# Two-term float32r q and k, with two heads on the array's two row halves, in an attention and mixture-of-experts layer

## The edit

q and k are split into two float32r terms each. Three products of terms are stacked, so a head takes 48 partitions (and two for the maximum), and two heads share the 128 partitions: one on rows 0 to 63, one on rows 64 to 127. Units S and B become P: a row-maximum score of one group on one half of the rows, and a turned score of another group on the other half, issued next to each other, with the sides swapped from unit to unit. The causal mask is added by two matmuls with 64 rows each. All stacks pass through DRAM (nothing is placed straight from SBUF), part of the first spills and loads are issued by ScalarE's queue, GpSimd makes no third term, PV1 comes behind PV0 by one group, and the maxima move by two transfers.

```diff
-TERM_PARTS = [(0, 0), (0, 1), (0, 2), (1, 0), (1, 1), (2, 0)]
+TERM_PARTS = [(0, 0), (0, 1), (1, 0)]
 TERMS = len(TERM_PARTS)
 SPILLS = TERMS * 2 * 16
-LOADS = 2 * 16
+LOADS = 4 * 16
 KS = TERMS * HS
-KM = KS + 3
+KM = KS + 2
+SIDE = P // 2
+PAIR = (0, 2, 1, 3)
 VW = HS + 1
...
-    "LX B0 S0 B1 B2 PV2 B3 S1 M MM V0 LR V1 S2 S3 S4 LD XS B4 "
-    "PV0 B5 B6 OT S5 S6 B7 S7 B8 Q0 QL0 Q1 QS0 QL1 C QS1 XB B9 S8 K0 LW KL0 K1 S9 KS0 PV1 KL1",
-    "B0 KS1 S0 B1 B2 S1 YT0 PV2 M MM YT1 LD S2 B3 S3 B4 OT S4 B5 "
-    "B6 PV0 S5 B7 S6 B8 S7 B9 S8 S9 WO0 WO1 ST LW PV1",
-    "B0 B1 PV2 M MM B2 RV S0 S1 B3 LD OT LN B4 S2 B5 S3 S4 PV0 "
-    "S5 B6 S6 LW B7 XN0 XN1 B8 S7 B9 S8 S9 R0 R1 PV1",
-    "B0 M B1 MM PV2 S0 B2 S1 B3 RK LD OT S2 S3 LW SC0 B4 B5 PV0 B6 B7 S4 S5 S6 S7 B8 SC1 B9 S8 SC2 S9 PV1 SC3",
+    "LX P0 P1 PV1 PV2 M MM V0 LR P2 V1 P3 LD XS P4 OT P5 PV0 P6 Q0 P7 Q1 QS0 C P8 QS1 XB K0 P9 LW K1 KS0 KS1",
+    "P0 P1 PV1 PV2 M MM YT0 P2 YT1 LD P3 OT P4 P5 PV0 P6 WO0 P7 WO1 ST P8 P9 LW",
+    "P0 P1 PV1 PV2 M MM RV P2 P3 LD OT LN P4 P5 PV0 P6 LW XN0 XN1 P7 P8 P9 R0 R1",
+    "P0 P1 PV1 PV2 M MM P2 RK P3 LD OT LW SC0 P4 P5 PV0 P6 SC1 P7 SC2 P8 P9 SC3",
 ]
 ORDER_LAST = [
-    "S0 S1 B0 B1 M S2 B2 PV2 B3 MM V0 LR LD V1 S3 B4 OT PV0 S4 "
-    "XB YT0 S5 B5 YT1 B6 B7 S6 B8 S7 B9 S8 S9 WO0 WO1 PV1 ST LW",
-    "B0 B1 M B2 S0 MM DW B3 S1 PV2 RV S2 S3 LN B4 S4 B5 PV0 OT "
-    "S5 B6 S6 B7 B8 XN0 XN1 S7 S8 S9 LW B9 R0 PV1 R1",
-    "B0 M B1 B2 MM DW PV2 B3 RK B4 OT B5 SC0 B6 SC1 B7 SC2 B8 PV0 LW B9 SC3 PV1",
-    "LW TE B0 B1 LT PV2 DW B2 B3 OT B4 B5 PV0 B6 B7 B8 B9 PV1",
+    "P0 P1 PV1 PV2 M MM V0 LR LD P2 V1 P3 OT P4 XB YT0 P5 PV0 YT1 P6 P7 P8 P9 WO0 WO1 ST LW",
+    "P0 P1 PV1 PV2 M MM DW P2 RV P3 LN P4 OT P5 PV0 P6 XN0 XN1 P7 P8 P9 LW R0 R1",
+    "B0 B1 PV1 PV2 M MM DW B2 B3 RK B4 OT B5 SC0 PV0 B6 SC1 B7 SC2 B8 LW B9 SC3",
+    "LW TE B0 B1 LT PV1 PV2 DW B2 B3 OT B4 B5 PV0 B6 B7 B8 B9",
 ]
...
-PROLOGUE = (items("W1 W0 XS W2 C Q0 QL0 DQ0 K0 KL0 DK0 W3 Q1 QL1 DQ1 K1 DK1 KL1 W4 V0 V1 QS1 KS1 PL2", -3)
-            + items("S0 S1 S2 S3 S4 S5 S6 S7 S8 S9", -2) + items("S0 S1 M MM PL3 S2 S3 S4 S5 S6 S7 S8 S9", -1))
-
-
-EPILOGUE = items("PV2 F00 OT LR DW XB F10 YT0 YT1 F01 WO0 WO1 ST F11 RV LN F21 F02 "
+WEIGHT_ORDER = (0, 1, 2, 3, 4)
+PROLOGUE = (items("W0 W1 XS W2 C Q0 QS0 K0 KS0 W3 Q1 K1 W4 PL0 PL1 V0 V1 QS1 KS1 PL2", -3)
+            + items("S0 S1 S2 S3 S4 S5 S6 S7 S8 S9", -2) + items("S0 S1 S2 M MM PL3 S3 S4 S5 S6 S7 S8 S9", -1))
+
+
...
-    qk_dram = nc.dram_tensor("qk_stacks", [NB, 2, NG, HS, TERMS, GH * T], BF16, kind="Internal").ap()
+    qk_dram = nc.dram_tensor("qk_stacks", [NB, 2, NG, HS, 2, TERMS, 2 * T], F32, kind="Internal").ap()
...
+        def wait_part(engine, p, i, m, bn, unit, b, per):
+
+            if p == 0:
+                engine.wait_ge(high_ready[m], bn * 2 + i + 1)
+            else:
+                wait_read(engine, unit, b, per)
+            apart(engine)
+
+        def spill_parts(engine, i, m, bn, unit, b, per):
+
+            for p in range(2):
+                wait_part(engine, p, i, m, bn, unit, b, per)
+                for term, of in enumerate(TERM_PARTS):
+                    if of[i] == p:
+                        dst = qk_dram[bass.ds(bn, 1), i, m * NG // CC:(m + 1) * NG // CC, :, :, term, :]
+                        engine.dma_start(dst.rearrange("o g d r (h t) -> (o g d r) h t", h=2), parts[i][:, p, m, :])\
+                            .then_inc(parts_out[m], 16)
+
+        def load_stack(engine, i, bn, g):
+
+            for side in range(2):
+                src = qk_dram[bass.ds(bn, 1), i, g, :, side].rearrange("o d s x -> (o d) s x")
+                dst = (q_stack, k_stack)[i][side * SIDE:side * SIDE + KS, 2 * g:2 * g + 2, :]
+                engine.dma_start(dst.rearrange("k h t -> k (h t)"), src).then_inc(stack_in[g], 16)
+
...
-                dst = q_stack[KS:KM, g4 * GH:(g4 + 1) * GH, :].rearrange("s h (k p) -> s (h k) p", p=P)
-                sp.dma_start(dst, maxT[:]).then_inc(max_in[g % 2], 16)
+                for side in range(2):
+                    rows = q_stack[side * SIDE + KS:side * SIDE + KM, 2 * g4:2 * g4 + 2, :]
+                    sp.dma_start(rows.rearrange("s h (k p) -> s (h k) p", p=P), maxT[side * P // 8:(side + 1) * P // 8, :])\
+                        .then_inc(max_in[g % 2], 16)
...
-                    elif name in ("DQ", "DK"):
-                        place_terms(int(name == "DK"), u)
+                        if not (order is PROLOGUE and (name, u) == ("KS", 0)):
+                            spill_parts(sp, int(name == "KS"), u, projected(b, g), split[name[0], u], b, per)
                     elif name == "PL":
-                        sp.wait_ge(parts_out[u // (NG // CC)], spilled(u // (NG // CC), 1))
-                        load_stacks(0, u)
+                        sp.wait_ge(parts_out[u * CC // NG], SPILLS)
+                        apart(sp)
+                        for i in range(1 if u * CC // NG == 0 else 2):
+                            load_stack(sp, i, 0, u)
...
-                    elif name == "S":
+                    elif name in ("S", "B", "P"):
                         g4 = (g + 2) % NG
-                        if u == 0:
+                        takes, turns = name != "B", name != "S"
+                        if takes and u == 0:
                             bs = b if g + 2 < NG else b + 1
-                            pe.wait_ge(stack_in[g4], stacked(g4, bs + 1))
-
-                        def scores(dst, h, qt):
-
-                            hh_ = g4 * GH + h
+                            pe.wait_ge(stack_in[g4], (bs + 1) * LOADS)
+                            apart(pe)
+                        if turns and u == 0 and first and g == 0:
+                            pe.wait_ge(stack_ones, 2 * 16)
+                            apart(pe)
+                            pe.wait_ge(weights_in, 2 * 16)
+                            apart(pe)
+                        if turns and u == 0:
+                            pe.wait_ge(max_in[g % 2], b * 64 + g // 2 * 32 + 32)
+                            apart(pe)
+                        if turns:
+                            wait(pe, exp_done, G * BANKS + u - 1)
+                        side = u % 2
+                        low, high = side * SIDE, (1 - side) * SIDE
+
+                        def score(qt, at, j=0):
+
                             w = (qt + 1) * P
-                            nc.tensor.matmul(dst[:, 0:w], q_stack[0:KS, hh_, qt * P:w], k_stack[0:KS, hh_, 0:w],
-                                             start=True, stop=False)
-                            return nc.tensor.matmul(dst[:, qt * P:w], ident_b[:], causal[:], start=False, stop=True)
-
-                        if u < 2:
-                            for j in range(2):
-                                last = scores(pa[:, s, j * 2 * P:(j + 1) * 2 * P], 2 * u + j, 1)
-                        elif u < 6:
-                            scores(pa[:, s, 0:3 * P], u - 2, 2)
-                            last = scores(pa[:, s, 3 * P:T], u - 2, 0)
+                            h4 = 2 * g4 + (PAIR[u % 4] % 2 if u < 8 else j)
+                            nc.tensor.matmul(pa[:, s, at:at + w], q_stack[high:high + KS, h4, qt * P:w].bitcast(F32R),
+                                             k_stack[high:high + KS, h4, 0:w].bitcast(F32R),
+                                             start=(at == 0), stop=False)
+
+                        def turned(kt, at, j=0):
+
+                            h4 = 2 * g + (PAIR[u % 4] % 2 if u < 8 else j)
+                            w = T - kt * P
+                            return nc.tensor.matmul(pb[:, u % 2, at:at + w],
+                                                    k_stack[low:low + KM, h4, kt * P:(kt + 1) * P].bitcast(F32R),
+                                                    q_stack[low:low + KM, h4, kt * P:T].bitcast(F32R),
+                                                    start=True, stop=True)
+
+                        if u < 4:
+                            if takes:
+                                score(2, 0)
+                            if turns:
+                                turned(0, 0).then_inc(scores_ready, 1)
+                            if takes:
+                                score(0, 3 * P)
+                            later = slice(2 * P, T)
+                        elif u < 8:
+                            if turns:
+                                turned(1, 0)
+                            if takes:
+                                score(3, 0)
+                            if turns:
+                                turned(3, 3 * P).then_inc(scores_ready, 1)
+                            later = slice(3 * P, T)
                         else:
-                            last = scores(pa[:, s, :], u - 6, 3)
+                            if turns:
+                                turned(2, 0, 0)
+                            if takes:
+                                score(1, 0, 0)
```

(194 more changed lines are left out.)

7 lines of the change are left out of this document (3 added, 4 removed).

## The computation

```python
def _L0_attn_ref(x, Wq, Wc, Wk, Wv, Wo, bo):        # x is 4 x 512 x 256, 16 heads of 16
    q = x @ Wq
    c_latent = x @ Wc                               # 128 wide
    k = c_latent @ Wk
    v = c_latent @ Wv
    ...
    scores = jnp.einsum('bhqd,bhkd->bhqk', q, k) * scale
    scores = jnp.where(causal, scores, jnp.finfo(scores.dtype).min)
    attn = jax.nn.softmax(scores, axis=-1)
    y = jnp.einsum('bhqk,bhkd->bhqd', attn, v)
    ...
    return y @ Wo + bo
...
x = _layernorm(x + attention(x), axis=-1)
x = _layernorm(x + ffn(x), axis=-1)                 # ffn: 8 experts, the best one of each token, times its sigmoid
```

## Baseline

| | us |
|---|---|
| median of 3 runs | 426.81 (426.56 to 427.2) |
| the profiled execution's own time | 424.43 |
| span of the profile | 422.6 |
| TensorE busy | 361.5 (86%) |
| VectorE busy | 258.7 (61%) |
| ScalarE busy | 170.2 (40%) |
| GpSimd busy | 141.1 (33%) |

### One profiled run, no edit

How to read it: one execution, slowest core, us unless ns; L and a number is a source line. 1 busy time by engine, 2 the same in 40 slices (tenths; PEclk the granted TensorE clock), 3 DMA queues, 4 the chain that set the end, 5 groups by cost and what they waited for, 6 DMA issues and landing times.

```text
span 422.6 us, 8396 instructions
## 1 busy us (share of the span) xinstructions
PE 361.5 (86%) x2290; PEld 219.9 (52%) x2291; DVE 258.7 (61%) x705; ACT 170.2 (40%) x329; POOL 141.1 (33%) x196
## 2 busy tenths in 40 slices
PE   1755698799987899888999997999789999999991
PEld 1533354345644665556657542566446666656661
DVE  4587359377796787787897974267633443434442
ACT  2210356357563557553655666524122222222120
POOL 2220243122642136722164235214422322333323
PEclk9986599699999799988999979999999999999998
DMA  5134627734565545467256444802411111110100
GB/s 154 52 109 145 196 75 228 226 100 152 182 198 170 177 133 188 151 205 217 59 174 176 152 144 142 262 24 86 135 52 33 29 37 50 47 46 27 40 7 0
DMA packets 37967, 50.47 MB, mean 119 GB/s; under 512 B 5424, under 2 KB 29107, under 8 KB 37939
## 3 DMA queue, kind: packets, MB, share of 16 engines
q1 hardware_dynamic: 35456, 45.47, 35.1%
q0 software_dynamic: 1872, 4.22, 2.8%
q10 hardware_dynamic: 611, 0.44, 0.3%
HBM read 31.88 MB, written 17.33 MB: 116 GB/s over the span
## 4 chain that ended last, share of the span: by engine, by line
PE 62%; SPq 18%; DMA 6%; issue 5%; ACT 4%; POOL 2%; DVE 2%; POOLq 0%; ACTq 0%; DVEq 0%
PE pa L574 19%; SPq L435 13%; PE pb L574 8%; PE pv L725 7%; PE pb L692 7%; PE pa L661 6%; PE pa L555 5%; SPq L447 3%; DMA down<-qk_stacks 3%; PE pa L663 3%; PE pb L585 2%; ACT probs L878 2%; PE pa L732 2%; PE pa L756 1%; PE pv L568 1%
## 5 line engine op out<-in xcount | busy, mean ns | idle before, releaser
L878 ACT ACTIVATE probs<-pb 128x512 f32<-128x512 f32 x160 | 90.1, 597 | 83.8 <-PE pb L692 83.4
L1212 POOL TENSOR_SCALAR_AFFINE_SELECT probs<-probs 128x512 f32<-128x512 f32 x64 | 40.0, 642 | 123.0 <-ACT probs L878 122.9
L692 PE MATMUL pb<-down 99*128 99x512 bf16 (+3 forms) x256 | 63.3, 327 | 16.9 <-DMA down<-maxT 13.5
L661 PE MATMUL pa<-down 96*128 96x256 bf16 (+3 forms) x256 | 68.4, 325 | 7.5 <-DMA down<-qk_stacks 3.1
L663 PE MATMUL pa<-causal,ident_b 128*128 128x128 bf16 x256 | 52.4, 235 | 0.0
L725 PE MATMUL pv<-probs,vv 128*32 128x256 f32 (+3 forms) x512 | 47.0, 464 | 2.4 <-POOL probs L1212 2.4
L1226 POOL DMA_INDIRECT out_dram<-probs,zi x23 | 25.1, 1090 | 69.1 <-DVE probs L972 67.5
L574 PE MATMUL pa<-gate,probs 128*128 x92 | 43.6, 597 | 2.2 <-ACT probs L834 1.8
L574 PE MATMUL pb<-down,probs 128*128 x184 | 43.8, 381 | 1.5 <-ACT probs L840 1.5
L947 DVE TENSOR_TENSOR probs<-pa,probs 128x512 f32<-128x512 f32 x23 | 15.9, 690 | 47.2 <-PE pa L574 42.0
L692 PEld LDWEIGHTS pb<-down 99*128 99x128 bf16 x256 | 21.5, 104 | 43.0 <-ACT probs L878 19.0
(11 more groups left out here) (148 smaller groups left out, 501.9 us busy)
## 6 DMA issues: line engine op xcount, KB each, us to landing
qk_stacks<-part SPq DMA_DIRECT2D x84, 128.0 KB, 2.1
down<-qk_stacks SPq DMA_DIRECT2D x28, 384.0 KB, 4.6
gate<-L_ffn_gate_w_dram SPq DMA_DIRECT2D x8, 512.0 KB
up<-L_ffn_up_w_dram SPq DMA_DIRECT2D x8, 512.0 KB
down<-L_ffn_down_w_dram SPq DMA_DIRECT2D x8, 512.0 KB, 4.7
xs<-expert_rows SPq DMA_DIRECT2D x23, 129.0 KB, 2.1
x_in<-x_turned_dram SPq DMA_DIRECT2D x4, 512.0 KB, 6.0
xr<-L_attn_x_dram SPq DMA_DIRECT2D x4, 512.0 KB, 3.6
```

The costliest lines, as they stand in the source:

```text
L661: nc.tensor.matmul(dst[:, 0:w], q_stack[0:KS, hh_, qt * P:w], k_stack[0:KS, hh_, 0:w], start=True, stop=False)
L692: return nc.tensor.matmul(pb[:, u % 2, col:col + w], k_stack[0:KM, hh_, kt * P:(kt + 1) * P], q_stack[0:KM, hh_, kt * P:T], start=True, st ...
L878: nc.scalar.activation(probs[:, u, :], pb[:, u % 2, :], ACT.Exp, scale=SCORE_SCALE)\
L1212: return g_.affine_select(out=view, in_=view, pattern=[[0, k] for k in blocks] + [[1, P]], compare_op=ALU.is_ge, fill=0.0, base=0, channel ...
```

## On the chip

Change in run time: +2.4%.

The kernel after takes 438.07 us (median of 4 runs, 434.7 to 439.3) beside 427.0 us before: ratio 1.0238, 95% interval 1.0173 to 1.0303. It is slower; whether by 2% or a little less, the interval leaves open.

The account below looks back on a forecast made before the run. The prediction took TensorE to bound the attention stage. From 427 us it subtracted 17 for scores in pairs and 6 for the prologue, giving 404 us, range 385 to 422.

Parts of the forecast that it names:

- the bound of the attention stage: Attention stage, 215 to 300 us: TensorE busy 77.71 of 85 us, VectorE 57.34, ScalarE 42.63.
- scores in pairs: Attention stage: products on opposite halves of the array's rows save 1.2 us a group (upper bound 2.2), 17 us over 14 groups.
- prologue: Before turned scores begin at 46.09 us: fewer serial SyncE transfer issues, about 17 instead of some 35, save 6 us.
- the wait for the exponential: Attention stage: each pair now also waits for the exponential two units back, a reason to stay under 2.2 us a group.
- a stretch with a clock of 0.96: Attention stage, 215 to 300 us: source of the durations used, such as 0.11 us for 256 columns and 0.22 for 512.
- The rival for "slower": Attention stage: halves do not overlap, scores take 6.2 us a group instead of 5.3, near 434 us; slower overall had chance 0.13.

## Review

### Why the prediction was wrong

The prediction was 404 us (385 to 422), faster with a chance of 0.85; the kernel took 438.07, 2.4% more than before. It took TensorE as the bound of the attention stage and summed 427 - 17 (scores in pairs) - 6 (prologue). The step that failed first is that this sum has no term for a wait for the stacks, the stored terms of q and k that a group's scores read.

**The main cause: the stack load comes too late for the new first unit.** Before, every group but one began with turned scores, which need only the row maxima, and the row-maximum scores that read the next stack came behind one or more of them. The change made both into one unit P0, which needs the maxima and the new stack before it can start, yet left the load behind the maxima in SyncE's order. Four loads are issued over some 3 us, the last lands 4 to 5 us later, and TensorE stood idle 15.7 us before P0 of five groups. With that load alone moved right behind P0, the kernel took 419.1 us, 2.2% less than the kernel before measured with it, and every one of these waits was gone. So the late load makes 19 of the 34 us between the forecast and the measured time. The prediction named the wait for the exponential that a pair takes on, which grew by 1.4 us in the turned stage (3.1 to 4.5), and overlooked the wait for the transfer.

**The waits cost clock as well as idle time.** During or right after each of the five waits TensorE's granted clock fell to its lower level, 1.2 GHz, and stayed there for 3.3 to 6.8 us, for example 0.51 of full speed from 72 to 79 us. The busy time lost in these five stretches is about 10.5 us, on top of the 15.7 idle. The Trainium skill (TensorE: Matmul & The Clock Gate, section "HAM oscillation — how this bites in real kernels") describes a kernel whose TensorE waits for transfers between bursts and starts the next burst at the lower clock; the trace agrees, with waits of 2.6 to 4.8 us here. In the whole turned stage the loss to the lower clock rose from 16.1 to 33.3 us; with the early load it was 18.2, with 15.6 us idle. Not all of the rise follows waits: the first group and the last two, where no wait for a stack stands, lost 16.0 us beside 6.8 before, and 15.6 of it remained with the early load. The prediction took durations from a stretch with a clock of 0.96 as if they would hold; after the change it was 0.86 there.

**The saving by pairs was mis-sized.** It was put at 1.2 us a group, 17 us over 14 groups. TensorE's work in the stage, at full clock, fell by 5.2 us (179.8 to 174.6), which is 0.37 us a group; three variants with the same products (the load moved, a unit moved between the router units, both) measured 176.7 to 177.6, so it may be as little as 0.16. The halves run side by side: two products start within 0.01 us of each other, and with both on the same half the early-load kernel took 449.27 us instead of 419.1, with 18.3 us more work at full clock. But the form that is paired is dearer. A unit with 512 columns of scores and 512 of turned products takes 0.79 us on one half, 0.56 on opposite halves, and took 0.50 in bf16, mask included. The first 384 columns take 0.28 us to the next start, where in bf16 they took 0.16 to 0.18. The f32 weight load takes 186 ns in the median, beside 98 in bf16, and the rows fit a load that is not hidden at the start of a unit: the second one on that half runs from 246.96 to 247.15 us and its product starts at 247.13. No run shows this by itself. The mask is two matmuls instead of one. The Trainium skill (TensorE: Matmul & The Clock Gate, section "Part 3: Packing small matmuls — row/col tiling") says that matmuls on distinct row groups run at the same time; this trace agrees, with the starts 0.01 us apart, and what the unit costs at its start has to be added. This term makes 12 to 15 of the 34 us.

**The rival for "slower" named the wrong mechanism.** It held that the halves do not overlap, and gave 434 us. The time came close by luck: the halves do overlap, and the late load made the kernel slower.

**The prologue was nearly right.** 6 us were forecast; turned products began at 42.2 instead of 46.1, 3.9 us earlier. SyncE's long row of issues is gone, but the round trip of the first stacks through DRAM holds the first score back to 28.4 us (23.8 before).

**What was ruled out.** Moving one unit between the two router units, whose 8-column matmuls run where the clock falls in some groups, left 437.18 us. The early load is no gain by itself either: in the kernel before, it made 434.13 out of 427.34 us, because the maxima then came late for units that needed only them.

What stays open: with the early load 40 slices of 1 us, out of 211, still run at the lower clock, 20 of them or more in the last two groups, where turned products stand alone on half of the rows. With the scores put on the same half as the turned products the loss to the clock was 35.5 us with only 11.0 us idle, so waits are not its only source. What starts these falls was not tried. Nor were the new place of PV1 and the two-part mask undone by themselves.

### What to carry to other kernels

When two units are merged, the merged one waits for the union of what they needed: list each input, and when the queue that brings it reaches that entry, before counting the cycles that overlap. An in-order issue queue has to be ordered by who needs what first; the right place of the same load was early after the merge and late before it. Size a packing gain from the packed form itself (weight load, doubled masks, clock), not from the columns of the form it replaces, and read the granted clock of the stretch on both sides.

### What the runs showed of the hardware

Float32r products on rows 0 to 63 and on rows 64 to 127 overlap: 384 and 512 columns started 0.01 us apart, and the next product on the first half came at +0.28 us, as it does for the 384 columns on one half.

The length of a wait hardly set what the clock cost behind it. Inside the turned stages of all the kernels measured, TensorE waited 18 times for 2.3 to 6.4 us. Around 17 of these waits, 1.6 to 3.1 us were lost to the 1.2 GHz level, 2.0 at the wait of 4.80 us and 3.1 at one of 6.44. The 18th, of 2.5 us with both products of a unit on one half, began a fall of some 20 us that lost 9.9. In the kernel before with the early load, idle time was 33.7 us and the loss 13.5; with the products on one half it was 11.0 and 35.5. So idle time alone does not give the loss.

TensorE can also stay at the lower clock while it is busy: 8.78 of 9.00 us from 253 to 262, at 0.50.
